# Second stage: x scaled and rounded by GpSimd, its turned form stored by VectorE

### Which function is being tuned?

```python
def bitlinear158(x, w):
    xn = simple_rms_norm(x)          # x / |x| * sqrt(d), by row
    xq = ste(xn, activation_quant(xn))   # round(x*127/max|x|), by row
    wq = ste(w, weight_quant(w))
    return jnp.einsum('bsi,oi->bso', xq, wq)

h = jax.nn.gelu(bitlinear158(x, w1), approximate=False)
h = jax.nn.gelu(h, approximate=False)
return bitlinear158(h, w2)
...
x = x + jnp.tanh(g_ffn[0]) * _L0_ffn_ref(_layernorm(x, axis=-1), L0_ffn_w1, L0_ffn_w2)
```

### What does the change do?

GpSimd subtracts the mean, multiplies by the row's scale and rounds, in three instructions, for tile n+3 in step n; VectorE did this in two. VectorE copies the turned x of tile n+2 out of PSUM, where ScalarE did, at the place in its step where it used to scale x. The first three tiles are rounded by GpSimd between its last operations of the first stage.

```diff
             in_fours(pool, step, 0, B, 4, 4)
+            def round_x(at):
+                if at.rep in (0, B - 3):
+                    pool.wait_ge(s_b0, PB_EARLY if at.rep == 0 else PB_LATE)
+                if at.rep >= 1:
+                    pool.wait_ge(s_xi, at.count(1, 0))
+                    apart(pool)
+                if at.rep >= 2:
+                    pool.wait_ge(s_xiT, at.count(1, -1))
+                    apart(pool)
+                x = x_all[:, bass.ds(at.b, 1), :].rearrange("p b d -> p (b d)")
+                one = lambda t: t.to_broadcast([P, D])
+                nc.gpsimd.tensor_tensor(xr[:, :], x, one(stat[:, bass.ds(at.b, 1), 0]),
+                                        ALU.subtract).then_inc(s_xr, 1)
+                pool.wait_ge(s_xr, at.count(2, 1))
+                apart(pool)
+                nc.gpsimd.tensor_tensor(xr[:, :], xr[:, :], one(tb[:, 7, bass.ds(at.b, 1)]),
+                                        ALU.mult).then_inc(s_xr, 1)
+                pool.wait_ge(s_xr, at.count(2, 2))
+                apart(pool)
+                nc.gpsimd.tensor_scalar(xi[:, at.odd, :], xr[:, :], ROUND, ROUND, ALU.add,
+                                        ALU.subtract).then_inc(s_xi, 1)
+
+            round_x(At(0, 0))
             write_o(four_at(B - 1))
             divide(four_at(B - 2))
+            round_x(At(0, 1))
             compact(four_at(B - 1))
+            round_x(At(1, 0))
...
             def step_b(at):
                 if at.real():
                     norm_b(at)
+                if at.plus(3).real():
+                    round_x(at.plus(3))
                 if at.rep == 0:
                     divide(four_at(B - 1))
...
-            def store_xiT(at):
-                act.wait_ge(s_xiT, at.count(1, 1))
-                if at.rep >= 2:
-                    act.wait_ge(s_h, at.count(1, -1))
-                nc.scalar.activation(xiT[:, at.odd, :, :],
-                                     psXT[:, 0:D].rearrange("p (c s) -> p c s", c=2), ACT.Copy)\
-                  .then_inc(s_xiTs, 1)
-
...
             def act_b(at):
                 last, nxt, two = at.plus(-1), at.plus(1), at.plus(2)
-                if two.real():
-                    store_xiT(two)
                 if nxt.real():
                     gelu(nxt)
...
-            def scale_x(at):
-                if at.rep >= 1:
-                    dve.wait_ge(s_xi, at.count(1, 0))
-                ts(xr[:, :], xb(at), stat[:, bass.ds(at.b, 1), 0], tb[:, 7, bass.ds(at.b, 1)],
-                   ALU.subtract, ALU.mult).then_inc(s_xr, 1)
-
-            def round_x(at):
-                dve.wait_ge(s_xr, at.count(1, 1))
+            def store_xiT(at):
+                dve.wait_ge(s_xiT, at.count(1, 1))
                 if at.rep >= 2:
-                    dve.wait_ge(s_xiT, at.count(1, -1))
-                ts(xi[:, at.odd, :], xr[:, :], ROUND, ROUND, ALU.add, ALU.subtract)\
-                    .then_inc(s_xi, 1)
+                    dve.wait_ge(s_h, at.count(1, -1))
+                nc.vector.tensor_copy(xiT[:, at.odd, :, :],
+                                      psXT[:, 0:D].rearrange("p (c s) -> p c s", c=2))\
+                  .then_inc(s_xiTs, 1)
...
-                if three.real():
-                    scale_x(three)
+                if two.real():
+                    store_xiT(two)
...
-                if three.real():
-                    round_x(three)
```

More of the change, by code:

```diff
@@ L1959, in step_b @@
             def step_b(at):
-                old, three = at.plus(-2), at.plus(3)
+                old, two = at.plus(-2), at.plus(2)
                 q = tq[:, at.odd, :]
```

### What did one profiled run look like?

How to read it: one execution, slowest core, us unless ns; L and a number is a source line. 1 busy time by engine, 2 the same in 40 slices (tenths; PEclk the granted TensorE clock), 3 DMA queues, 4 the chain that set the end, 5 groups by cost and what they waited for, 6 DMA issues and landing times.

```text
span 669.0 us, 15946 instructions
## 1 busy us (share of the span) xinstructions
PE 568.0 (85%) x4775; PEld 350.8 (52%) x4781; DVE 524.5 (78%) x1172; ACT 408.2 (61%) x824; POOL 315.4 (47%) x408
## 2 busy tenths in 40 slices
PE   2488798999999988655776999899889999999996
PEld 1233343433444333233545999789555566777744
DVE  4889899898899997879998788688674446666658
ACT  1347777877877776687897343365552326666631
POOL 3756777777767751423222022345517632444420
PEclk9968999999999998969899999899999999999999
DMA  9743676666666661119961112112142223344356
GB/s 310 235 120 113 174 206 208 184 176 191 181 175 195 195 205 59 61 49 421 201 186 32 32 50 64 47 49 72 40 143 105 89 81 88 114 127 122 104 194 223
DMA packets 78785, 93.99 MB, mean 140 GB/s; under 512 B 14370, under 2 KB 66082, under 8 KB 78082
## 3 DMA queue, kind: packets, MB, share of 16 engines
q1 hardware_dynamic: 68082, 70.14, 35.1%
q0 software_dynamic: 10320, 22.01, 10.2%
q10 hardware_dynamic: 320, 1.05, 0.5%
HBM read 53.21 MB, written 40.78 MB: 141 GB/s over the span
## 4 chain that ended last, share of the span: by engine, by line
PE 43%; issue 17%; POOL 12%; DVE 12%; DMA 9%; ACT 4%; SPq 1%; POOLq 1%; DVEq 1%; ACTq 0%
PE pair L1416 5%; PE pair L1438 4%; PE pair L1555 4%; PE pair L1629 4%; DMA fourth_arena<-o_scratch 3%; PE bank L1605 3%; DMA o_scratch<-first_arena 3%; PE pair L1605 3%; DVE nmax L1712 2%; PE bank L1451 2%; PE bank L1416 2%; POOL third_arena L737 2%; POOL fourth_arena L736 2%; POOL fourth_arena L775 2%; DMA first_arena<-qk_scratch 2%
## 5 line engine op out<-in xcount | busy, mean ns | idle before, releaser
L925 ACT ACTIVATE first_arena<-pair 128x512 f32<-128x512 f32 x256 | 138.1, 592 | 46.8 <-PE pair L1208 45.5
L1712 DVE TENSOR_REDUCE nmax<-pair 128x4 f32<-128x1024 f32 x128 | 151.6, 1206 | 11.0 <-PE pair L1216 10.3
L1208 PE MATMUL pair<-first_arena 64*128 64x256 bf16 x512 | 87.5, 280 | 12.5 <-DVE nmax L1712 6.2
L1258 PE MATMUL bank<-first_arena 128*32 128x256 f32 x1024 | 82.9, 396 | 7.2 <-ACT first_arena L932 6.5
L1216 PE MATMUL pair<-first_arena 64*128 64x256 bf16 x512 | 85.7, 285 | 3.4 <-DMA first_arena<-qk_scratch 2.0
L1208 PEld LDWEIGHTS pair<-first_arena 64*128 64x128 bf16 x512 | 34.7, 96 | 66.9 <-ACT first_arena L925 26.5
L877 POOL DMA_INDIRECT y_scratch<-first_arena x39 | 37.4, 959 | 62.7 <-DVE first_arena L2319 62.4
L1416 PE MATMUL pair<-fourth_arena,second_arena 128*128 128x512 f16 x192 | 45.4, 379 | 0.0
L1258 PEld LDWEIGHTS bank<-first_arena 128*32 128x32 f32 x1024 | 21.0, 108 | 39.3 <-issue 36.0
L834 POOL TENSOR_TENSOR rstdd<-vard,half_pow 128x1 f32<-128x1 f32 x16 | 8.8, 548 | 68.0 <-DVE vard L2106 68.0
L2265 DVE SCALAR_TENSOR_TENSOR third_arena<-pair,wsc,third_arena 128x512 f32<-128x512 f32 (+1 forms) x24 | 18.0, 750 | 28.1 <-ACT third_arena L1117 21.8
(11 more groups left out here) (247 smaller groups left out, 1438.5 us busy)
## 6 DMA issues: line engine op xcount, KB each, us to landing
first_arena<-qk_scratch SPq DMA_DIRECT2D x16, 1024.0 KB, 5.3
qk_scratch<-third_arena SPq DMA_DIRECT2D x64, 192.0 KB, 3.3
o_scratch<-first_arena POOLq DMA_DIRECT2D x16, 512.0 KB, 3.3
first_arena<-sort_scratch SPq DMA_DIRECT2D x39, 130.0 KB
sort_scratch<-zrow SPq DMA_DIRECT2D x1, 4992.0 KB, 41.7
first_arena<-in_wgu SPq DMA_DIRECT2D x1, 4224.0 KB
fourth_arena<-o_scratch POOLq DMA_DIRECT2D x32, 128.0 KB, 3.9
first_arena<-y_scratch SPq DMA_DIRECT2D x4, 1024.0 KB, 8.8
```

Source lines behind the costliest of these rows:

```text
L925: nc.scalar.activation(pT[:, h % 8, :], psST[h % 2][:, :], ACT.Exp, scale=float(HD) ** -0.5).then_inc(s_exp, 1)
L1208: return nc.tensor.matmul(psST[hf][:, c * D:c * D + D], stk[rows, at.four, 1, s, c * P:c * P + P], stk[rows, at.four, 0, s, :], start=True ...
L1258: ins = nc.tensor.matmul(psPV[32 * j:32 * j + 32, (g % 2) * D:(g % 2) * D + D], vst[:, at.odd, c, h, :], pT[:, h % 8, c * D:c * D + D], st ...
L1712: nc.vector.tensor_reduce(nmax[:, at.odd, i, c, :, 2 * j:2 * j + 2], psS[n % 2][:, :].rearrange("p (f h m) -> p f h m", f=2, h=2), AX.X, A ...
```

### What were the times without the change?

| | |
|---|---|
| time, median of 3 | 668.49 us (668.02 to 677.14) |
| the profiled execution: its own time, its span | 670.83 us, 669.0 us |
| TensorE's mean granted clock over the span | 0.972 |
| busy in 304 to 361.6 us: TensorE, VectorE, ScalarE, GpSimd | 39.75, 55.30, 52.43, 13.68 us |
| longest maximum of VectorE in this stage (L1977), 128x1024 | 1.21 us |
| norm of GpSimd (L815), 128x1, mean | 554 ns |
| addition of GpSimd in the first stage (L736), 128x256 f32, mean | 758 ns |
| casts of GpSimd in the first stage, f32 to bf16: 128x512 (L739), 128x768 (L737), mean | 609 ns, 826 ns |

### What happened to the run time?

Run time went up by 1.6%.

The changed kernel takes 681.84 us (median of 4 runs, 679.04 to 683.1) where the kernel before takes 670.92 us beside it (668.02 to 677.14). The ratio is 1.0162, 95% interval 1.0122 to 1.0201: it is slower. The profiled execution has a span of 680.3 us, against 669.0 us before.

The account below looks back on a forecast made before the run. The prediction took ScalarE and VectorE to bound the second stage together. Steps going from about 4.33 to 4.6 us cost 0.27 x 13 = 3.5 us, less about 1 us at the start: 671 us, range 665.5 to 679.

Parts of the forecast that it names:

- ScalarE and VectorE bound the stage together, GpSimd has room: Second stage, 304 to 361.6 us: ScalarE back to back, VectorE 55.3 of 57.6 us busy, GpSimd only 13.7.
- The move frees 0.28 us a step of ScalarE, which could then run steps of 4.05 us, and about 0.2 us of VectorE: Second stage's 4.33 us steps: ScalarE could fall to 4.05, VectorE to 4.13; 14 steps would give back 2.8 us.
- A loop over two steps, squares, norm, three operations, turn, product, turn, store, sums to 8.7 us: Second stage, GpSimd through TensorE to ScalarE's store: about 5.5 us behind the squares, about 4.35 us a step.
- TensorE's work in that loop has its full-clock length: Unspoken, in the two-step loop: TensorE's turn of x, second product and turn of hidden values, at most 3.05 us.
- VectorE and GpSimd hold each other up, about 0.9 us a step at first, which settles at 4.6 us a step: Second stage: three of VectorE's eight short operations a step could lose 0.3 us each under GpSimd's work, partly ended by sliding.
- The start gains 1 us, as ScalarE no longer waits for the second turned x: Start of the second stage: about 1 us gained, since ScalarE's wait for the second turned x goes.

### Why was the prediction wrong?

**Main cause.** GpSimd's rounding of x waits for the squares of a tile, and TensorE's second product and its turn of the hidden values wait for that rounding. The waits that this loop gives TensorE bring its granted clock down from 1.00 to 0.50 just when its work stands in the loop: the clock's mean was 0.82 from 322 to 358 us, 1.00 before the change. Two steps took 10.33 us instead of 8.64. Two kernels show that both are needed, the loop and the low clock. With the loop opened on TensorE's side alone (turn of x moved behind the second product and the turn of the hidden values), nine steps took 38.95 us against 45.28 changed and 38.88 before. With the loop kept and TensorE's waits filled with products that nobody reads, the clock stayed at 1.00, nine steps took 39.39 us, and the ratio to the kernel before fell from 1.0162 to 1.0038. The rest of the loss lies at the start of the stage, 3.9 us in the traces. With the turn moved and the start as before the change, the ratio was 0.9968 (0.9922 to 1.0014).

With neither loss there is no measurable gain, as ScalarE's step didn't get shorter: the first gelu waits for the squares of the tile before, 0.36 us from the start of their last instruction with the store of the turned x in between, and 0.36 us in the mean without it.

Point by point:

- *ScalarE and VectorE bound the stage together, GpSimd has room.* For ScalarE it held: it ran without waits in the nine steps before. Whether VectorE alone would have bound the steps isn't shown; with 0.40 us taken off it and the loop open they stayed at 4.33 us. GpSimd had room in busy time, but its own work then took 4.21 us of a step, and it lacked the room in order.
- *The move frees 0.28 us a step of ScalarE, which could then run steps of 4.05 us, and about 0.2 us of VectorE.* For ScalarE this failed: the store had filled a wait that stayed when it went. For VectorE it was too little: by the prediction's own terms (0.41 and 0.28 off, a copy like the scaling on) 0.28 us, and as the copy took 0.29 us, 0.40. None of it reached the time: with only the store moved the ratio was 1.0015, and with the loop open a step took 4.33 us, as before.
- *A loop over two steps, squares, norm, three operations, turn, product, turn, store, sums to 8.7 us.* The mechanism was right, and with the clock up two steps took 8.78 us, with 5.6 us from the squares to the store where 5.5 were forecast. That the sum came out is in part luck: the rounding took 1.07 us at its fastest and not 0.4 to 0.7, the two operations ahead of it 0.61 us each and not 0.75. And of the 5.5 us, 2.75 to 3.05 were left for TensorE and for gaps that the sum doesn't name; with the clock up TensorE took 2.2 us of the measured 5.6, and gaps on GpSimd about 0.6.
- *TensorE's work in that loop has its full-clock length.* This step failed, and it was never said aloud: at most 3.05 us stood in the sum for turn, product and turn. They took 3.70 us to the store, 2.19 with the clock held up. These 1.5 us in two steps are most of the steady loss of 1.7.
- *VectorE and GpSimd hold each other up, about 0.9 us a step at first, which settles at 4.6 us a step.* The effect exists, the size failed. With GpSimd doing the same work and the loop open, steps took 4.33 us; VectorE's rounding of the hidden values was stretched by 0.11 us, and its one-column operations not at all. Reading one wait of a 16-column operation in the first stage as the price of three short operations in every step was too much. The Trainium skill, page "SBUF — State Buffer", section "Who interferes with whom", says that the port pair which VectorE shares with GpSimd is an exclusive lock that whoever starts first holds for its whole instruction. The operation that took 0.41 instead of 0.16 us and ended with GpSimd's cast fits that.
- *The start gains 1 us, as ScalarE no longer waits for the second turned x.* This failed in sign. It looked at ScalarE's wait and not at what stands behind the rounding in GpSimd's and TensorE's queues: the read-back of the first stage's last tile, and TensorE's merge of its last but one, for which VectorE waited 2.84 us. The start cost 3.9 us in the traces, and to give it back to VectorE and ScalarE gained 2.4.

So 671 us was the sum of a gain on ScalarE that isn't there, a hold-up that was too large, a clock that wasn't priced and a start with the wrong sign; the measured 681.84 us lies above the range of 665.5 to 679.

Of the clock, the Trainium skill, page "TensorE: Matmul & The Clock Gate", section "What's actually happening", says that the gate is set by how busy the engine has recently been and knows two levels, 1.2 and 2.4 GHz. The trace of the changed kernel agrees: 0.50 for 3 us behind two waits of 1.44 and 0.96 us that have 1 us of work between them, and 1.00 from 316 to 356 us where the waits were filled.

### What carries over to other kernels?

Room on an engine is room in its queue at a place: an operation moved behind one that waits takes on that wait, and everything behind its consumer in another in-order queue takes it on too. Follow such a chain until it comes back to its own start, divide by the number of steps, and price TensorE's part of it at the lower clock as well, since here the waits that the chain made brought the clock down. Before counting what an engine gains by losing an instruction, see what the next one on it waits for: here it waited just as long without the store. Look at the first tiles apart from the steady steps; here they were a third of the loss.

### What did the runs show of the hardware?

- GpSimd's add and subtract of the same constant with an f32 input and a bf16 output of 128x256 took 1.07 us at its fastest, longer than its operation on two f32 tensors of that shape (0.61 us) with the second broadcast from one column. VectorE took 0.28 us for the first.
- TensorE's clock fell without any long idle time: 0.50 from 332 us on, after waits of 1.44 and 0.96 us. The kernel before, with waits of up to 1.0 and up to 0.6 us a step, stayed at 1.00 from 322 to 358 us. With the store left on ScalarE and only the scaling and rounding moved, it was still 1.00 behind a wait of 2.15 us, and fell to 0.50 behind one of 2.20 us two steps later.
- Fourteen extra products a step made the changed kernel faster, not slower: ratio to the kernel before 1.0038 with them, 1.0162 without.
- ScalarE's gelu that waited for the squares ahead of it on the same engine started 0.28 to 0.48 us behind the start of their last instruction (0.19 us long), and 0.36 us with a 128x256 store in between: the store cost no time there.
- VectorE's 128x1024 rounding (0.75 us alone) and GpSimd's 128x1 operation (0.55 us alone) took 0.92 and 0.98 us when they ran side by side at 333 to 334.5 us; VectorE's one-column operations kept their 0.14 to 0.21 us.
